# Turnover between edge passes: first rows loaded ahead, combination beside the last store, query scan ahead of the gathered rows, scatters not waited for

**Profiler page.** The page is one execution under the profiler, slowest core; times in us unless marked ns, Lnnn a source line. Parts: engine busy times, 40 slices in busy tenths (PEclk is TensorE's granted clock), DMA queues, the critical chain, the costliest instruction groups (busy, mean ns, idle before and its releaser), DMA issues. The chain is left out here.

```text
span 14380.9 us, 86025 instructions
## 1 busy us (share of the span) xinstructions
PE 2558.5 (18%) x17725; PEld 1847.0 (13%) x17725; DVE 6924.8 (48%) x9974; ACT 4726.9 (33%) x5307; POOL 10024.2 (70%) x10181
## 2 busy tenths in 40 slices
PE   7688888600000000100000100000100000000000
PEld 3366666400000000100000100000100000000000
DVE  8677777698444444444444444444444444211112
ACT  7666666576222222222222222222222222111111
POOL 2277777644777776777776777776777776677776
PEclk9977777655555555555555555555555555555555
DMA  8033333486333333333333333333333333111111
GB/s 322 17 111 112 111 111 112 138 323 239 87 94 94 95 97 74 87 96 94 94 95 77 86 96 94 94 94 76 87 94 96 94 94 79 35 42 41 40 40 37
DMA packets 1412762, 1438.93 MB, mean 100 GB/s; under 512 B 1074228, under 2 KB 1158900, under 8 KB 1397988
## 3 DMA queue, kind: packets, MB, share of 16 engines
q1 hardware_dynamic: 1017094, 694.29, 17.8%
q0 software_dynamic: 347104, 503.20, 14.9%
q10 hardware_dynamic: 48510, 240.90, 4.1%
HBM read 925.19 MB, written 512.45 MB: 100 GB/s over the span
## 5 line engine op out<-in xcount | busy, mean ns | idle before, releaser
L1479 POOL DMA_INDIRECT arena<-node_rows,ea x6272 | 5943.1, 948 | 2037.1 <-issue 2002.5
L1566 DVE SCALAR_TENSOR_TENSOR arena<-ea,arena 128x1120 f32<-128x1120 f32 x224 | 299.4, 1337 | 3904.1 <-DMA arena<-node_rows,ea 3904.1
L900 POOL DMA_INDIRECT edge_rows_by_src<-rows_pl,pos_pl x1568 | 1635.9, 1043 | 512.2 <-issue 472.4
L1479 POOL DMA_INDIRECT arena<-source_rows,pair_i x1568 | 1479.5, 944 | 545.9 <-issue 500.0
L1617 DVE TENSOR_TENSOR_SCAN v<-banks,v 128x1421 f32<-128x1421 f32 (+1 forms) x280 | 869.7, 3106 | 1450.3 <-ACT v L1501 1442.6
L1713 PE MATMUL banks<-ident,vc 128*49 128x128 f32 x6 | 2.5, 422 | 8186.1 <-DVE diag L1729 8186.1
L1511 ACT ACTIVATE banks<-d 128x28 f32<-128x28 f32 x224 | 44.5, 198 | 4228.4 <-DVE d L1597 4228.4
L1713 PEld LDWEIGHTS banks<-ident,vc 128*49 128x49 f32 x6 | 0.9, 157 | 8187.7 <-issue 8187.7
L1523 ACT COPY so<-v 128x1372 f32<-128x1372 f32 (+1 forms) x280 | 760.0, 2714 | 181.4 <-DVE v L1617 181.4
L1572 DVE TENSOR_TENSOR_SCAN banks<-banks,qi 128x1392 f32<-128x1392 f32 x224 | 686.7, 3066 | 7.7
L1501 ACT COPY v<-arena 128x1344 f32<-128x1344 f32 x56 | 137.6, 2457 | 1317.1 <-DMA arena<-source_rows,pair_i 1317.1
(11 more groups left out here) (351 smaller groups left out, 12120.3 us busy)
## 6 DMA issues: line engine op xcount, KB each, us to landing
state_rows<-so ACTq DMA_DIRECT2D x336, 700.0 KB, 3.3
arena<-fill_rows SPq DMA_DIRECT2D x280, 672.0 KB, 11.5
ea<-edge_rows_by_src SPq DMA_DIRECT2D x224, 574.0 KB, 5.4
arena<-node_rows,ea POOLq DMA_INDIRECT x6272
er<-edge_rows_by_src SPq DMA_DIRECT2D x37, 2408.0 KB, 9.9
dst_fill_rows<-zeros_cn SPq DMA_DIRECT2D x56, 1134.0 KB
new_d_pl<-dst_fill_rows SPq DMA_DIRECT2D x196, 324.0 KB
arena<-edge_rows_by_src SPq DMA_DIRECT2D x19, 2408.0 KB, 9.8
```

What stands on the lines that cost most here:

```text
L900: nc.gpsimd.indirect_dma_start(out=wide, out_offset=bass.IndirectOffsetOnAxis(ap=pos[q][:, j:j + 1], axis=0), in_=rows[q][:, j, :], in_off ...
L1479: nc.gpsimd.indirect_dma_start(out=out, out_offset=None, in_=src, in_offset=bass.IndirectOffsetOnAxis(ap=idx, axis=0)).then_inc(m["g_lande ...
L1566: nc.vector.scalar_tensor_tensor(gh[:, :, 0:RBF], ea[h][:, :, 0:RBF], 0.1, gh[:, :, 0:RBF], ALU.mult, ALU.add).then_inc(m["rows_used"][h], 1)
```

**Old kernel.**

| what | value |
| --- | --- |
| time, median of 3 runs (lowest to highest) | 14420.36 us (14415.06 to 14446.65) |
| profiled execution: its own time / its span | 14382.77 us / 14380.9 us |
| GpSimd busy | 10024.2 us (70%) |
| VectorE busy | 6924.8 us (48%) |
| ScalarE busy | 4726.9 us (33%) |
| TensorE busy | 2558.5 us (18%) |
| gathers of the four layer passes (GpSimd, line 1479) | 6272, mean 948 ns |

**Task.**

```python
for i in range(L):                                   # L = 4
    Q = _ln(h @ Wq[i], gq[i], bq[i])
    K = _ln(h @ Wk[i], gk[i], bk[i])
    qi = Q[src]; kj = K[dst]
    score = (qi * kj).sum(-1) + 0.1 * (edge_attr * qi[:, :RBF]).sum(-1) + logm[dst]
    smax = segment_max(score, src)
    es = exp(minimum(score - smax[src], 20.0))
    denom = segment_sum(es, src)
    alpha = es / (denom[src] + 1e-10)
    m = h[dst] @ Wm[i]
    aggi = segment_sum(alpha[:, None] * m, src)
    z = concatenate([h, aggi], axis=-1) @ Wu[i]
    z = where(z > 0, z, 0.01 * z)
    h = _ln(h + z, go[i], bo[i])
# then: x = layernorm(x + h); out = layernorm(x + degree-normalised sum of x over neighbours)
```

**Change tried.**

- The turnover's SyncE loads the first two tiles of edge rows of the next pass as its first act; inside a pass each load of rows is for the pair after. The arena that the turnover uses is moved up by one tile's gather buffer, so that the first gathers don't write over rows still being scattered.
- The turnover's GpSimd no longer waits until the scatters of `fill_rows` and the gather of `qc` have landed. In their place SyncE waits for the scatters before the first fill load, GpSimd before the gathers of the second tile of each pair, and VectorE for `qc` before a layer pass.
- The combination across partitions is cut in two. For layer passes its first part (diagonal, transposes, scan, first exponential, scan) moves into the end of the pass, behind the last tile on VectorE and behind the issue of the last store on ScalarE; only what needs the gathered row `fx` stays in the turnover.
- In the layer pass the query scan stands before the wait for the gathered rows, instead of behind it and the addition of the edge attributes.
- ScalarE waits for a store of states when it next writes that buffer, and at the pass's end, instead of at the end of every pair.

```diff
@@ -1180,6 +1180,7 @@
     setup_dma, setup_chain = sem("setup_dma"), sem("setup_chain")
     kc_ready, kc_dma, began = sem("kc_ready"), sem("kc_dma"), sem("began")
     go, pe_go = sem("pool_go"), sem("pe_go")
+    sp_go, dve_go, act_go = sem("sp_go"), sem("dve_go"), sem("act_go")
 
     def root_site(name):
         return sem(f"var_{name}"), sem(f"std_{name}")
@@ -1219,6 +1220,7 @@
 
                 for name in ("rows_used", "g_used", "qi_ready", "prod_done", "so_ready"):
                     nc.vector.sem_inc(PS[name][h], 1)
+                nc.vector.sem_inc(PS["so_stored"][h], 16)
             for h in range(2):
                 c.link(nc.vector.memset(so[h][:, :, :], 0.0))
             c.link(nc.vector.memset(wu[:, :], 0.0))
@@ -1450,17 +1452,25 @@
 
             @block.sync
             def _(sp):
-                with sp.Fori(0, PAIRS) as i:
+                def fills(i, h):
+
+                    sp.wait_ge(m["qi_ready"][h], done * PAIRS + i + 1)
+                    sp.dma_start(pf_all[:, 2 + h, :], fill_v[:, bass.ds((2 * i + h) * (TC * H), TC * H)]
+                                 ).then_inc(m["fill_landed"][h], 16)
+
+                if kind == "layer":
+                    sp.wait_ge(fill_sent, 16 * NB * run + 16 * NB)
+                    nc.sync.sem_inc(sp_go, 1)
+                with sp.Fori(0, PAIRS - 1) as i:
                     for h in range(2):
-                        n = done * PAIRS + i + 1
-                        k = 2 * i + h
-                        sp.wait_ge(m["rows_used"][h], n)
-                        sp.dma_start(rbuf[h][:, :, :], rows_v[:, bass.ds(k * TC, TC), :]
+                        if kind == "layer":
+                            fills(i, h)
+                        sp.wait_ge(m["rows_used"][h], done * PAIRS + i + 2)
+                        sp.dma_start(rbuf[h][:, :, :], rows_v[:, bass.ds((2 * i + h + 2) * TC, TC), :]
                                      ).then_inc(m["row_landed"][h], 16)
-                        if kind == "layer":
-                            sp.wait_ge(m["qi_ready"][h], n)
-                            sp.dma_start(pf_all[:, 2 + h, :], fill_v[:, bass.ds(k * (TC * H), TC * H)]
-                                         ).then_inc(m["fill_landed"][h], 16)
+                if kind == "layer":
+                    for h in range(2):
+                        fills(PAIRS - 1, h)
 
             @block.gpsimd
             def _(pool):
@@ -1470,6 +1480,9 @@
                         pool.wait_ge(m["row_landed"][h], rows_in(n))
                         pool.wait_ge(m["g_used"][h], n)
                         nc.gpsimd.sem_inc(go, 1)
+                        if kind == "layer" and h == 1:
+                            pool.wait_ge(fill_sent, 16 * NB * run + 16 * NB)
+                            nc.gpsimd.sem_inc(go, 1)
                         for t in range(TC):
                             if kind == "nbr":
                                 idx, src, out = pair_i[h][:, t, 0:1], qnodes, g_all[:, h, t, 0:H]
@@ -1517,6 +1530,7 @@
 
                     n = done * PAIRS + i + 1
                     act.wait_ge(m["v_done"][h], n)
+                    act.wait_ge(m["so_stored"][h], 16 * n)
                     w = H if kind == "nbr" else H + 1
                     if kind == "layer":
                         nc.scalar.copy(so[h][:, :, H + 1], mx[h][:, 1:TC + 1])
@@ -1526,21 +1540,29 @@
                     act.dma_start(state_v[:, bass.ds((2 * i + h) * TC, TC), :], so[h][:, :, :]
                                   ).then_inc(m["so_stored"][h], 16)
 
-                def stored(i):
-                    for h in range(2):
-                        act.wait_ge(m["so_stored"][h], 16 * (done * PAIRS + i + 1))
-
                 with act.Fori(0, PAIRS) as i:
                     for h in range(2):
                         spread(i, h)
                         if kind == "layer":
                             exponentials(i, h)
                         store(i, h)
-                    stored(i)
+                if kind == "layer":
+                    fin_act_first(act, run + 1)
+                for h in range(2):
+                    act.wait_ge(m["so_stored"][h], 16 * (done * PAIRS + PAIRS) + 16)
+                    nc.scalar.sem_inc(act_go, 1)
+
+            if kind == "layer":
+                @block.tensor
+                def _(pe):
+                    fin_pe(pe, run + 1)
 
             @block.vector
             def _(dve):
                 per = {"layer": 31, "nbr": 4}[kind]
+                if kind == "layer":
+                    dve.wait_ge(qc_got, 16 * run + 16)
+                    nc.vector.sem_inc(dve_go, 1)
                 with dve.Fori(0, PAIRS) as i:
                     c = Chain(dve, m["chain", kind], (run * PAIRS + i) * per)
                     for h in range(2):
@@ -1562,16 +1584,16 @@
                             if h == 0:
                                 c.link(nc.vector.memset(ce_ps[:, :, 0], 0.0))
 
-                            dve.wait_ge(m["g_landed", kind][h], 16 * TC * (run * PAIRS + i + 1))
-                            nc.vector.scalar_tensor_tensor(gh[:, :, 0:RBF], ea[h][:, :, 0:RBF], 0.1,
-                                                           gh[:, :, 0:RBF], ALU.mult, ALU.add
-                                                           ).then_inc(m["rows_used"][h], 1)
                             dve.wait_ge(m["qi_ready"][h], n + 1)
                             dve.wait_ge(m["cf_ready"][h], n)
                             c.link(nc.vector.tensor_copy(qi[h][:, :, 0], qc[:, :]))
                             c.link(nc.vector.tensor_tensor_scan(flat(cq_ps), flat(cq_ps), flat(qi[h][:, :, :]),
                                                                 0.0, ALU.mult, ALU.add))
                             c.link(nc.vector.tensor_copy(qc[:, :], cq_ps[:, :, TC]))
+                            dve.wait_ge(m["g_landed", kind][h], 16 * TC * (run * PAIRS + i + 1))
+                            nc.vector.scalar_tensor_tensor(gh[:, :, 0:RBF], ea[h][:, :, 0:RBF], 0.1,
+                                                           gh[:, :, 0:RBF], ALU.mult, ALU.add
+                                                           ).then_inc(m["rows_used"][h], 1)
                             dve.wait_ge(m["rows_used"][h], n + 1)
                             c.link(nc.vector.tensor_tensor(
                                 prod, cq_ps[:, :, 1:TC + 1].rearrange("p f t -> p t f"), gh[:, :, 0:H], ALU.mult))
@@ -1624,6 +1646,8 @@
                         else:
                             c.link(nc.vector.tensor_copy(vc[:, 0:w], v[h][:, 0:w, TC]))
                     c.last(per)
+                if kind == "layer":
+                    fin_dve_first(dve, run + 1)
 
 
     def crossings(tag):
@@ -1685,7 +1709,7 @@
     fin_chain, parts, ps_ok, ex = sem("fin_chain"), sem("parts"), sem("fin_ps"), sem("fin_exp")
     fixed, fix_sent = sem("fix_got"), sem("fix_sent")
     ns_got = [sem(f"ns_got{g}") for g in range(NG)]
-    FIN = 12
+    FIN, FIN_FIRST = 12, 7
     fin_before_exp = 9
 
     def fin_pool(run, key):
@@ -1718,13 +1742,16 @@
         nc.tensor.transpose(bank[2][:, 0:H + 1], vcar[:, 0:P], ident[0:H + 1, 0:H + 1])
         nc.tensor.transpose(bank[3][:, 0:H + 1], mcar[:, 0:P], ident[0:H + 1, 0:H + 1]).then_inc(ps_ok, 1)
 
-    def fin_act(act, run):
+    def fin_act_first(act, run):
         act.wait_ge(parts, 4 * run + 2)
         nc.scalar.activation(arg[:, :], arg[:, :], ACT.Exp).then_inc(ex, 1)
+
+    def fin_act_second(act, run):
         act.wait_ge(fin_chain, FIN * run + fin_before_exp)
         nc.scalar.activation(fa[:, :], fa[:, :], ACT.Exp).then_inc(ex, 1)
 
-    def fin_dve(dve, run):
+    def fin_dve_first(dve, run):
+
         c = Chain(dve, fin_chain, FIN * run)
         nc.vector.tensor_scalar(diag[:, :], ident[:, :], mc[:, 0:1], None, ALU.mult).then_inc(parts, 1)
         c.link(nc.vector.memset(mcar[:, 0:1], -BIG))
@@ -1741,6 +1768,11 @@
         c.link(nc.vector.tensor_tensor(mr[:, :], arg[:, 0:P], bank[0][0:H + 1, 0:P], ALU.mult))
         nc.vector.tensor_tensor_scan(vcar[:, 1:P + 1], arg[:, P:2 * P], mr[:, :], 0.0, ALU.mult, ALU.add
                                      ).then_inc(parts, 1)
+        c.last(FIN_FIRST)
+
+    def fin_dve_second(dve, run):
+
+        c = Chain(dve, fin_chain, FIN * run + FIN_FIRST)
         dve.wait_ge(ps_ok, 2 * run + 2)
         dve.wait_ge(fixed, 16 * run + 16)
         c.link(nc.vector.tensor_tensor(fm[:, :], fx[:, H + 1:ST], bank[3][:, 0:1], ALU.max))
@@ -1753,7 +1785,15 @@
                                               fx[:, 0:H + 1], ALU.mult, ALU.add))
         nc.vector.tensor_copy(fx[:, H + 1:ST], fm[:, :]).then_inc(parts, 1)
         dve.wait_ge(parts, 4 * run + 4)
-        c.last(FIN)
+        c.last(FIN - FIN_FIRST)
+
+    def fin_act(act, run):
+        fin_act_first(act, run)
+        fin_act_second(act, run)
+
+    def fin_dve(dve, run):
+        fin_dve_first(dve, run)
```

(26 more changed lines are left out.)

**Outcome.** About level: a run takes 0.33% less time than it did.

The changed kernel takes 14374.83 us (median of 7 runs, 14361.38 to 14383.21) where the kernel before takes 14420.36 us: 45.5 us less, ratio 0.9967 with a 95% interval of 0.9958 to 0.9977. That lies inside the forecast range of 14343 to 14397 us and 4 us above the forecast of 14371 us.

A forecast was written before the change was run, and what follows sets the result against it. GpSimd's issue of indirect DMAs was taken to bound the kernel, so idle time between passes counts. Savings of 28 + 2.5 + 20, about 50 us, less a little, gave 14371 us, range 14343 to 14397.

The forecast's parts named there:

- the start of a pass: Before each layer pass's first gather: of 8.68 us only about 1.5 stays, saving some 7 us four times, 28 of 34.6 us.
- The end of a pass: Last gather of a layer pass until fx is scattered back: 4.9 us saved, four times, 20 us.
- the neighbour pass: GpSimd's 45.9 us wait ahead of that pass is mostly the turnover itself; only its tail goes, an estimated 2.5 us.
- the change of block: Start of a layer pass: the only part of the 8.68 us wait that stays, about 1.5 us.
- The scan ahead of the gathered rows: End of a layer pass: 3.06 us scan and two small copies leave the chain to the last store, 3.4 us.
- The combination's first part: End of a layer pass: it hides behind the store; fx then waits about 5 instead of 6.39 us.
- little: Turnover: an unsized deduction from the sum of about 50 us, where early loads of rows delay fx.
- The feared cost: Added wait in every pair computes its value on GpSimd: 0.5 us in 112 pairs, 56 us, time 14426 us; slower 0.03.

**Why the prediction was right, and where its steps missed.**

- **Main cause: GpSimd has less time between passes in which it issues nothing.** GpSimd issues the gathers and bounds the passes. Its waits between passes fell by 41 us in the traces, beside a timed gain of 45.5 us. The largest part is the start of a pass: before each of the four layer passes GpSimd waited 8.4 to 9.0 us for the first edge rows, 34.6 us in all. With the rows loaded in the turnover and the scatters not waited for, its first gather follows after 0.30 us, as any gather does: 33.4 us less. The end of a pass gave 5.8 us, and the start of the neighbour pass 1.9 us.
- **The parts are not independent.** With the start of a pass undone alone (rows loaded by the pass itself, waits for the scatters back) the wait for the rows returned to 34.0 us, yet the kernel took 14362.3 us where the changed one took 14346.3 us and the kernel before 14392.9 us. So the other parts of the change alone are worth 30.7 us, and the early rows only 16 us on top of them, because the early loads also slow the end of a pass.
- **The start of a pass was put too low.** The forecast was 28 of the 34.6 us: it left 1.5 us in each pass for the change of block, a price that no row had shown, and the trace has 0.30 us in its place.
- **Why it could be read off one row.** Inside a pass GpSimd waited almost only for its own issue, 2502 us over 7835 gathers, and that total is the same after the change (2501 us). So the time in which it has nothing to issue between passes can be added up.
- **The scan ahead of the gathered rows came near its size.** Taking the 3.06 us scan and two copies out of the chain from the last landed row to the store of states was put at 3.4 us. That chain fell from 20.67 to 17.20 us at the end of the first layer pass, 3.47 us, and GpSimd's wait from the last gather of a pass to the gather of fx (the one row of each partition that the combination across partitions changes) fell from 26.5 to 22.9 us, 3.65 us on average. No run takes the scan alone. The combination's first part did hide beside the store: its last scan on VectorE ended at 5694.2 us, and the fx gather began at 5696.5 us.
- **The step that failed: the end of a pass was put at 20 us and gave 5.8.** The forecast had fx scattered back 5 us after its gather instead of 6.39 us, "less a little where the early loads of rows delay fx", and nothing for the wait behind the scatter. (Its two parts, 3.4 and 1.4 us, add up to 4.8 us and not 4.9, so to 19 us over four passes.) Instead the wait for fx grew to 7.45 us and the one behind it from 2.04 to 3.48 us: +8.8 us over the span, which ate most of the 14.6 us gained ahead of fx. The early loads are the cause: two of 574 KB, issued first in the turnover, and fx landed 5.8 us after its gather's start. Issued behind the scatter of fx, they leave it landing after 2.5 us, the two waits fall to 4.12 and 2.03 us in that turnover, and the kernel takes 14318.1 us against 14389.3 us of the kernel before. Over the span the end of a pass is then worth 21.6 us in the waits (14.5 ahead of fx, 37.2 - 29.8 for fx, less 0.3 behind it), about the forecast amount. So the term was right for a kernel that loads the rows a little later, and the misjudged size was the "little": 16 us.
- The Trainium skill, DMA: Bandwidth & Descriptors, section "Queues, rings and completion order", says that a DMA engine goes round between the queues it has work for, a packet at a time. That the small gather of fx waits behind loads of another queue, 5.8 instead of 2.5 us, agrees with it in kind.
- **The neighbour pass** was put at 2.5 us and gave 1.9 us (45.9 to 44.0 us): the wait that is left with the rows loaded early is the turnover itself.
- **The feared cost did not come.** An added wait with a computed value in every pair was priced at 56 us if it stopped GpSimd for 0.5 us each; its waits for its own issue stayed at 2501 us.
- **That the sum came so near is partly luck: the misses offset each other.** The start was put 5 us too low and the end 14 us too high. The waits of the two traces add up to 41 us where 50 us were forecast (28 at the starts, 20 at the ends, 2.5 ahead of the neighbour pass); the timed difference is 45.5 us with an interval of about 33 to 61 us, which holds both.
- **Why the first two traces show only 8 us.** In the first trace of the changed kernel 53 gathers took about 2.08 instead of 0.94 us, in that of the kernel before 20, and the four layer passes together were 33.4 us longer. Two smaller differences nearly cancel: the part ahead of the first turnover was 4.8 us longer, and the scatters of queries 3.8 us shorter. The 53 are not fixed by the change: the same kernel run once more had 27, and was 46.6 us faster than the kernel before. In the trace with 53, VectorE's addition began on average 2.46 us after the start of its tile's last gather, in the other traces 2.49 to 2.50 us; what moved it in that execution stays open. No trace of the kernel before at its 14420 us was taken.

**What to carry to other kernels.**

Where one engine's issue bounds a loop, look for the places where it has nothing to issue, and add up the idle time of its first instruction behind each: that sum, not the busy shares, prices a change between stages (41 us here, beside 45.5 us timed). A load that is moved ahead can get in the way of a small transfer that is waited for at its new place, as fx here, which landed after 5.8 instead of 2.5 us; put it behind that transfer, still far ahead of its use. And compare the difference of two profiled spans with that of the timed medians before explaining it: here the one was 8 us and the other 45.5 us.

**What the runs showed of the hardware.**

A gather issued by GpSimd can be held by one VectorE instruction. In all eight traces the second gather of a second tile lasts 2.0 to 2.1 us where VectorE's addition for the tile before (two inputs in SBUF, 1.32 us) began 0.04 to 0.13 us ahead of it, and 0.94 us where it began later than that; a held gather ends 0.81 to 0.82 us after the addition does. Begun up to 0.04 us ahead of a gather that still gets through, the addition lasts 1.35 to 1.40 instead of 1.32 us. At 1.14 us a meeting (2.08 - 0.94) and 17 to 53 meetings in an execution, an estimate of the price is 19 to 60 us. This is read from the traces; no run here moved the addition out of the way.

The Trainium skill, SBUF — State Buffer, section "Who interferes with whom", says that a VectorE instruction with two SBUF inputs contends with a GpSimd instruction that reads SBUF. The traces agree for a gather, which reads its indices there. The Trainium skill, same page, section "SBUF: two separate sides", says that the one which starts first holds the other off for its whole length. The traces agree where the addition is clearly first (the gather waits for its end). They differ where the gather begins first: an addition that begins while the gather runs still takes 1.32 to 1.36 us, and does not lose the rest of the gather's 0.94 us.
